# Attention and quantised feed-forward on eight cores: row preparation of the feed-forward in another stage, and a first stage in batches of four row tiles

## What was changed

The feed-forward's rows are no longer prepared in the first stage. In the pipeline, two tiles ahead of their use, a row tile is loaded again from the input, normalised on ScalarE with a scale that was computed once for all 16 tiles, multiplied and shifted on GpSimd, scaled and rounded, and then transposed by two DMA transposes straight into the tile that TensorE reads. The store of these rows to HBM, their load and their TensorE transposes are gone.

The first stage goes in eight batches of four row tiles. The small operations of the normalisation are done for four tiles at once, placed between the evictions by a list of slots. It has eight row buffers in place of four, six banks for products in place of four, its own order of loads, and the casts of Wk and Wq to bf16 are on GpSimd, in place of VectorE. The stores of the queries are issued by GpSimd.

```diff
@@ first stage: loads, casts
-            x = [sb(es_a, f"x{i}", [128, H], F32) for i in range(4)]
+            x = [sb(es_a, f"x{i}", [128, H], F32) for i in range(8)]
+            PB, TB = pb[0:6], pb[6:8]
...
+                    load_x(0)
+                    load_x(1)
+                    e.dma_start(out=identb[:], in_=d["ident_b"]).then_inc(a_c, 16)
+                    load_x(2)
+                    load_x(3)
+                    load_wk(0)
+                    load_wk(1)
...
+                    load_x(4)
+                    load_wq(0)
+                    load_x(5)
+                    load_wq(1)
...
+                    for pi in range(8):
+                        e.wait_ge(a_wk[pi], 16)
+                        e.tensor_copy(wk[:, pi * 1024:(pi + 1) * 1024], stage_k(pi)).then_inc(a_wkc, 1)
                     for pi in range(8):
+                        e.wait_ge(a_wq[pi], 16)
+                        e.tensor_copy(wq[:, pi * 1024:(pi + 1) * 1024], stage_q(pi)).then_inc(a_wqc, 1)
@@ first stage: TensorE
-                    e.wait_ge(a_c, 64)
+                    e.wait_ge(a_c, 16)
                     for t in range(4):
                         xn_transposes(t)
-                    for n in range(32):
-                        product(n, 0, wk, a_wkc)
-                        if n + 4 < NT_K:
-                            xn_transposes(n + 4)
-                        product(n, 1, wk, a_wkc)
-                        if n < 16:
-                            product(n, 0, wq, a_wqc)
-                            product(n, 1, wq, a_wqc)
-                            xq_transposes(n)
+                    for g in range(8):
+                        for s in range(banks(g)):
+                            product(g, s)
+                            if s in TR_SLOTS[g]:
+                                xn_transposes(4 * g + 4 + TR_SLOTS[g].index(s))
@@ first stage: VectorE
+                    for g in range(8):
+                        for s in range(banks(g)):
+                            evict(g, s)
+                            t = stat_tile(g, s)
+                            if t is not None:
+                                row_stats(t)
+                            b = norm_batch(g, s)
+                            if b is not None:
+                                norm_rin(4 * b, 4)
+                            b = norm_batch(g, s - 1) if s else None
+                            if b is not None:
+                                norm_bias(4 * b, 4, b + 2)
@@ pipeline: the DMA queue
-                            src = q_d[t] if t < 16 else xq_d[t - 16]
-                            e.dma_start(out=tin[t % 2][:], in_=src).then_inc(p_in[t % 2], 16)
+                            e.dma_start(out=tin[t % 2][:], in_=q_d[t]).then_inc(p_in[t % 2], 16)
...
+                        if 16 <= i + 2 < 32:
+                            t = i + 2
+                            e.wait_ge(p_f, 8 * i + 8)
+                            e.wait_ge(p_cx, t - 15)
+                            for h in range(2):
+                                e.dma_start_transpose(
+                                    out=tin[t % 2][:, h * 512:(h + 1) * 512].rearrange("p (s q) -> p s q", s=4),
+                                    in_=xqb[t % 2][:, h * 512:(h + 1) * 512]).then_inc(p_in[t % 2], 16)
@@ pipeline: GpSimd
+                    for f in range(16):
+                        e.wait_ge(p_ln, f + 1)
+                        e.tensor_tensor(out=l2[f % 2], in0=l2[f % 2], in1=gamma, op=ALU.mult).then_inc(p_gm, 1)
+                        e.wait_ge(p_gm, f + 1)
+                        e.tensor_tensor(out=l2[f % 2], in0=l2[f % 2], in1=beta, op=ALU.add).then_inc(p_bt, 1)
+                        if f + 2 < 16:
+                            e.wait_ge(p_qx, f + 1)
+                            load_row(f + 2)
@@ pipeline: VectorE, after the eviction of chunk c
+                            if 16 <= i + 2 < 32:
+                                if c == (4 if i < 16 else 3):
+                                    row_scale(i + 2)
+                                if c == (5 if i < 16 else 4):
+                                    row_centre(i + 2)
@@ pipeline: ScalarE, feed-forward tiles
                             for c in range(4):
                                 quant(i, c)
                             if i == 16:
                                 out_evict(15)
+                            if i + 2 < 32:
+                                row_norm(i + 2)
                             for c in range(8):
...
                                 if i + 1 < 32:
                                     gelu(i + 1, c)
+                                if c == 3 and i + 2 < 32:
+                                    row_round(i + 2)
```

More of the change, by code:

```diff
@@ L33 @@
 MV = 0
[L34 to L52, removed]
+RSD = 64
+NMR = 96
+RS2 = 128
+NM2 = 144
+RIN = 160
+W2A, W2B = 192, 208
+A127 = 224
+RQ = 240
+C0 = 256
+MAGP = 260
+EB = 262
+QM = 264
+LS = 265
+RL = 266
+TOT = 268
+MW = 270
+SW = 272
+HM, HA = 274, 275
+SX2 = 276
+SC2 = 278
+AMX = 280
+SX = 282
+TR_SLOTS = ((11, 12, 13, 14), (9, 11, 12, 14), (9, 11, 12, 14), (9, 11, 12, 14),
+            (1, 3, 4, 6), (1, 3, 4, 6), (1, 3, 4, 6), ())
+STAT_SLOTS = ((4, 5, 6, 7), (0, 1, 2, 3, 7, 9, 11), (0, 4, 6, 8, 10), (0, 2, 4, 6, 10, 12),
+              (0, 1, 4, 6), (0, 2), (), ())
+NORM_SLOTS = ((8,), (4,), (1, 11), (7,), (2,), (3,), (), ())
 ABS_STEP = (1, 1, 2, 2, 2, 2, 2, 1)
@@ L127, in build_nc, with mv, mean, var @@
             wq = big1[:, 24576:32768]
-            gamma = big0[:, 20480:22528].bitcast(F32)
-            beta = big0[:, 22528:24576].bitcast(F32)
-            ln2 = [big0[:, 24576 + i * 2048:24576 + (i + 1) * 2048].bitcast(F32) for i in range(4)]
             qst_v = qst[:].rearrange("p (t f) -> p t f", t=4)
[L133 to L136, removed]
+            def mv(t, n):
+                return st[:, MV + 2 * t:MV + 2 * (t + n)].rearrange("p (t s) -> p t s", s=2)
+            def mean(t, n):
+                return mv(t, n)[:, :, 0]
+            def var(t, n):
+                return mv(t, n)[:, :, 1]
+            PB, TB = pb[0:6], pb[6:8]
+            a_c = sem("a_identity_loaded")
+            a_b = sem("a_biases_loaded")
+            a_x = [sem(f"a_x_loaded{i}") for i in range(8)]
             a_wk = [sem(f"a_wk_loaded{i}") for i in range(8)]
@@ L216, in _, with load_tab @@
-                    e.wait_ge(a_xsp[0], 16 * 8)
-                    e.wait_ge(a_xsp[1], 16 * 8)
+                        if 8 <= t < 12 and t % 4 >= 2:
+                            e.wait_ge(a_xnv, t - 9)
+                        elif 8 <= t:
+                            e.wait_ge(a_xn, applied(t - 8))
+                        e.dma_start(out=x[t % 8][:], in_=d["x_keys"][t * 128:(t + 1) * 128, :]).then_inc(a_x[t % 8], 16)
+                    def load_tab(g, b):
+                        if g:
+                            e.wait_ge(a_ev, bank0(g) - 8 + 2 * b + 2)
+                        e.dma_start(out=tab[b][:], in_=d["rope_c"][4 * g + b]).then_inc(a_tab[b], 16)
@@ new lines, in _ @@
+                    load_wk(1)
+                    e.dma_start(out=bk[:], in_=d["bk_c"]).then_inc(a_b, 16)
+                    load_tab(0, 0)
+                    load_wk(2)
+                    load_wk(3)
+                    load_tab(0, 1)
+                    load_wk(4)
+                    load_wk(5)
+                    load_tab(0, 2)
+                    load_wk(6)
+                    load_wk(7)
+                    load_tab(0, 3)
+                    e.dma_start(out=bq[:], in_=d["bq_c"]).then_inc(a_b, 16)
@@ new lines, in _ @@
+                    load_x(4)
+                    load_wq(0)
+                    load_x(5)
+                    load_wq(1)
+                    load_x(6)
+                    load_wq(2)
+                    load_x(7)
+                    for pi in range(3, 8):
+                        load_wq(pi)
+                    for t in range(8, 12):
+                        load_x(t)
+                    for g in range(7):
+                        if 1 <= g <= 2:
+                            for j in range(4):
+                                load_x(12 + 4 * g + j)
+                        for b in range(4):
+                            if g == 0:
+                                load_x(12 + b)
+                            load_tab(g + 1, b)
+                            if 2 <= g <= 3:
+                                load_x(16 + 4 * g + b)
@@ new lines, in _ @@
+                @blk.gpsimd
+                def _(e):
+                    for pi in range(8):
+                        e.wait_ge(a_wk[pi], 16)
+                        e.tensor_copy(wk[:, pi * 1024:(pi + 1) * 1024], stage_k(pi)).then_inc(a_wkc, 1)
+                    for pi in range(8):
+                        e.wait_ge(a_wq[pi], 16)
+                        e.tensor_copy(wq[:, pi * 1024:(pi + 1) * 1024], stage_q(pi)).then_inc(a_wqc, 1)
+                    for g in range(4):
```

(140 more changed lines are left out.)

294 lines of the change are left out of this document (80 added, 214 removed).

## The program it belongs to

```python
def layernorm0(x):                      # no gain, no shift
    return (x - mean(x)) / sqrt(var(x) + 1e-5)
xn = layernorm0(x)                      # x: 4 x 4096 x 1024
# attention: one head of 1024; the table t is applied to q and k
q, k, v = xn @ Wq.T + bq, xn @ Wk.T + bk, xn @ Wv.T + bv
q, k = q * t + rotate(q) * t, k * t + rotate(k) * t
att = softmax(q @ k.T / sqrt(512)) @ v
# feed-forward: 1024 -> 4096 -> 1024, 8-bit rows, weights in {-1, 0, 1}
h = layernorm(xn) * gamma + beta
h = gelu(qlinear(h, w1, b1))            # rows: round(h * 127 / max|h|)
ffn = qlinear(h, w2, b2)                # weights: round(w / mean|w|), clipped
out = x + att + ffn
```

## The kernel as it stood

| what | us |
|---|---|
| median of 3 runs (lowest, highest) | 1306.54 (1291.3, 1373.31) |
| the profiled execution's own time | 1283.51 |
| its span, slowest core (fastest core) | 1281.9 (1268.7) |
| TensorE matmuls busy in that span | 1162.5 (91%) |
| VectorE busy | 745.6 (58%) |
| ScalarE busy | 451.6 (35%) |
| GpSimd busy | 200.7 (16%) |

### Its profile

The page is one execution under the profiler, slowest core; times in us unless marked ns, Lnnn a source line. Parts: engine busy times, 40 slices in busy tenths (PEclk is TensorE's granted clock), DMA queues, the critical chain, the costliest instruction groups (busy, mean ns, idle before and its releaser), DMA issues.

```text
span 1281.9 us, 19038 instructions; the slowest of 8 cores (1268.7 to 1281.9 us)
## 1 busy us (share of the span) xinstructions
PE 1162.5 (91%) x5634; PEld 532.9 (42%) x5634; DVE 745.6 (58%) x1493; ACT 451.6 (35%) x755; POOL 200.7 (16%) x249
## 2 busy tenths in 40 slices
PE   0288999897999999999999999989999999999997
PEld 0134444342444444444444444434444444444443
DVE  2788886632345444777777772445555445555542
ACT  1445664412344433221222122323443333443332
POOL 1444520003012112222232220000000000000000
PEclk9979999998999999999999999989999999999999
DMA  8534555429599999999999977473333432333433
GB/s 283 178 99 124 151 179 171 148 75 255 99 271 285 270 240 287 231 237 218 239 242 237 239 187 242 102 182 83 79 85 89 107 80 74 83 86 87 91 91 83
DMA packets 202726, 211.07 MB, mean 165 GB/s; under 512 B 146816, under 2 KB 155008, under 8 KB 202624
## 3 DMA queue, kind: packets, MB, share of 16 engines
q1 hardware_dynamic: 179680, 129.10, 39.9%
q0 software_dynamic: 22944, 80.75, 22.7%
HBM read 142.68 MB, written 33.55 MB: 137 GB/s over the span
## 4 chain that ended last, share of the span: by engine, by line
PE 58%; DMA 8%; DVE 4%; issue 4%; ACT 2%; SPq 0%; DVEq 0%; POOL 0%; ACTq 0%; POOLq 0%
PE pb L634 28%; PE pb L618 27%; DMA stg<-w_c 4%; PE pb L655 3%; DMA w1q_sp<-stg 2%; DMA pt<-pr 2%; ACT pr L874 1%; DVE fb L697 1%; DVE stg L772 1%; DVE stg L767 1%; DMA xr<-b_bc 1%; ACT ob L884 0%; ACT stg L903 0%; SPq L545 0%; PE pb L646 0%
## 5 line engine op out<-in xcount | busy, mean ns | idle before, releaser
L634 PE MATMUL pb<-big,pt 128*128 128x512 bf16 (+1 forms) x2048 | 477.6, 382 | 12.7 <-DMA pt<-pr 12.7
L618 PE MATMUL pb<-big,tin 128*128 128x512 bf16 (+1 forms) x2048 | 481.3, 383 | 3.8 <-DVE fb L697 2.7
L634 PEld LDWEIGHTS pb<-big,pt 128*128 128x128 bf16 x2048 | 201.3, 98 | 258.1 <-issue 19.6
L618 PEld LDWEIGHTS pb<-big,tin 128*128 128x128 bf16 x2048 | 201.3, 99 | 246.8 <-issue 13.3
L720 DVE SCALAR_TENSOR_TENSOR fb<-pb,st,big 128x512 f32<-128x512 f32 x128 | 96.1, 751 | 193.1 <-PE pb L618 186.4
L874 ACT ACTIVATE pr<-fb,st 128x512 bf16<-128x512 f32 x128 | 90.6, 710 | 256.0 <-DVE st L705 255.8
L895 ACT ACTIVATE fb<-fb 128x512 f32<-128x512 f32 x128 | 80.3, 628 | 258.4 <-DVE fb L720 258.4
L697 DVE TENSOR_SCALAR_CACHE_REDUCE fb<-pb 128x512 f32<-128x512 f32 x128 | 87.6, 687 | 106.2 <-PE pb L618 95.8
L249 PE MATMUL pb<-xnT,wk 128*128 128x512 bf16 x512 | 122.3, 389 | 2.0 <-ACT xnT L398 2.0
L584 POOL DMA_DIRECT2D stg<-w_c x128 | 69.9, 547 | 306.1 <-DVE stg L772 135.5
L890 ACT ACTIVATE pr<-fb,st 128x512 f16<-128x512 f32 x128 | 93.5, 800 | 28.1 <-DVE st L742 28.1
(11 more groups left out here) (71 smaller groups left out, 763.2 us busy)
## 6 DMA issues: line engine op xcount, KB each, us to landing
stg<-w_c POOLq DMA_DIRECT2D x128, 512.0 KB, 6.2
x<-x_keys SPq DMA_DIRECT2D x32, 512.0 KB, 4.6
tab<-rope_c SPq DMA_DIRECT2D x32, 256.0 KB, 4.9
xr<-x_keys SPq DMA_DIRECT2D x16, 512.0 KB, 6.5
partial<-xr SPq DMA_DIRECT2D x16, 512.0 KB, 5.7
xr<-partial SPq DMA_DIRECT2D x16, 512.0 KB, 4.3
out<-xr SPq DMA_DIRECT2D x16, 512.0 KB, 3.1
big<-wk_c SPq DMA_DIRECT2D x8, 512.0 KB, 18.1
```

Source lines behind the costliest of these rows:

```text
L618: mm = e.matmul(FB[k % 4][:], tin[t % 2][:, j * 128:(j + 1) * 128], (big0[:, c * 4096 + j * 512:c * 4096 + (j + 1) * 512] if t < 16 else w ...
L634: mm = e.matmul(OB[h][:], pt[:, c * 512 + s * 128:c * 512 + (s + 1) * 128], (big1[:, c * 4096 + s * 1024 + h * 512:c * 4096 + s * 1024 + ( ...
```

## Timing with the edit

New time over old: 0.9476, so faster.

The kernel after takes 1229.62 us (median of 4 runs) against 1303.33 us before (4 runs). The ratio is 0.9476, with a 95% interval of 0.9349 to 0.9603. In some executions of either kernel the cores of one die ran at a lower granted clock (1350.75 us after, 1373.31 before); the medians are of all four, the ratio leaves such slow ones out. The profiled execution took 1224.23 us, its span is 1222.7 us on the slowest core, 59.2 us less than the span before.

The account below looks back on a forecast made before the run. TensorE was taken to bound the kernel, idling in the first stage and gapless afterwards. Removing 84 us at most, less waits that remain, nets about -52; with 5 us perhaps lost crossing, profiled 1283.5 becomes about 1237, median 1246, range 1222 to 1279.

Parts of the forecast that it names:

- Net about -52 us: First stage: predicted net change after subtracting what must remain from the 84 us removed at most, most of it on the path.
- 32 us of waits that must remain: First stage: an estimated 20 us of start plus some 12 us of query products waiting for weights.
- 84 that go: First stage, removed at most: 42.2 us waiting for normalised rows, 31.9 for one constant, 9.8 of TensorE transposes.
- 20 us for the start: Start of first stage: estimated time to load, normalise and transpose four row tiles before the first product.
- 12 for the weights of the first queries: First batch: 13 MB up to the last of Wq take 48 us, so query products wait some 12 us more.
- 42.2 us of waiting for ScalarE's normalisation: First stage: TensorE's wait for normalised rows, to go as four row tiles share one chain and eight buffers run ahead.
- TensorE stays full: Feed-forward: row work issued two tiles ahead on half idle engines was expected to leave TensorE full in tiles of about 27 us.
- The rival: Pipeline: row chain blocks VectorE and ScalarE, 15 tiles lose 4.8 us each, 72 us, ending near 1326; slower by over 2% 0.06.
- The crossing may lose 5 us: Passage from attention to feed-forward: the row work moved into the pipeline may cost 5 us there.

## Review

### Why the prediction was right, and where its sum was off

The forecast was 1246 us, in a range of 1222 to 1279; it came out at 1229.6. Direction and range held. The sum behind it goes by the profiled execution, 1283.5 us to about 1237, which is a gain of 46.5 us; there it was 59.3. The first stage gained 23 us more than forecast and the crossing cost 7 us more, so that the total is this close is in part luck: the two misses have opposite signs.

**The main cause.** The gain is the first stage, which became 75.3 us shorter (282.5 to 207.2). Of that, 42.4 us come with the row work's leaving: with it taken out of the kernel before and put nowhere, the pipeline begins at 240.1 us. The larger part of these, 26.4 us, comes from the 32 GpSimd passes alone: with only those left out the pipeline began at 256.1 us. The passes held VectorE, whose casts of 0.69 us took 2.03 and whose products of single columns took 0.89 in place of 0.16 us, and the normalised rows that TensorE waited for stood behind these: ScalarE, which makes them, waited 40.8 us for these products, and 17.3 without the passes. TensorE's waits fell by 21.6 us with the passes, and its busy time by 4.8, at a higher granted clock. The other 16.0 us of the row work are about its transposes on TensorE (9.8) and 7.4 us less of waiting. A further 4.4 us are the constant that is no longer queued behind the weights, once the row work is gone (moved alone, in the kernel before, it gained 14.6). The last 28.5 us are the batches, with the order of the loads and the deeper row buffers: the start up to the second four tiles is 18.5 us shorter, where tiles went one at a time and the sixth row tile was queued behind Wq, and at the end of the stage TensorE no longer waits 0.87 us for the chain of each tile, some 10 us. These last two are read from traces of the kernel without row work and with the early constant, not from a run each.

**"Net about -52 us" in the first stage: the term that was mis-sized.** It takes 32 us of waits that must remain off 84 that go. Three things were off in it. First, the waits that remain: 20 us for the start, which it gives as an estimate without its working, and 12 for the weights of the first queries. The start was as estimated: the first product came at 21.0 us. The 12 us didn't come, though the weights were no earlier than it said: the cast of the last piece of Wq began at 49.1 us, where 48 had been forecast for its load. The query products took each piece as it was ready, with transposes between them, and TensorE waited only 1.5 us for casts of Wq. All waits of the stage together are 20.4 us. Second, and smaller, 6.0 us of waits before, for casts of Wq and for the copies of transposed rows, were not counted among those that go. Third, the price of a waiting TensorE was counted as idle time alone. Before, from 50 to 100 us its granted clock was 0.80 and 0.86 of full speed, after a stretch in which it was nearly idle; after, it was 1.00 there. The same 768 products became 8.7 us shorter, about 7 of them in that stretch. With the transposes gone (9.8 us) and the waits down from 80.1 to 20.4, this makes 78 us; such rows overlap a little, and the stage measured 75.3.

**Why the rows came late** was half in the prediction. It read 42.2 us of waiting for ScalarE's normalisation as a chain that was too long. With the GpSimd passes alone left out, 25.5 us of this wait stayed: that is the chain. The other 16.7 us were VectorE, held by GpSimd, for which there was a sign: casts of Wk and Wq, the same operation on the same shape, took 1.22 and 2.03 us on the mean.

**"TensorE stays full" in the feed-forward: right.** The part from the first product with W2 to the end took 434.4 us before and 432.0 after, and 431.7 in the kernel after with no row work in the pipeline. The rival, that each of 15 tiles loses the 4.8 us of its GpSimd passes, didn't come about, though the hold did: VectorE's centring of 128x512 took 0.60 us on the mean in place of 0.29, as some wait out a GpSimd pass. There it stood off the path, as TensorE was busy 100 of 100 us. (The rival's 1326 us don't follow from the forecast: 72 us more than 1246 are 1318.)

**"The crossing may lose 5 us": too small.** It took 59.1 us against 47.4 before and 44.1 with no row work in the pipeline. The forecast counted engines, which are half idle there. What was short was a place in an in-order list: a wait for the first prepared row tile, put ahead of the loads of W1, held back those, and behind them a store and the transposes that TensorE needed next. With five of the eight chunks of W1 issued ahead of that wait the crossing took 51.6 us. The other 7.5 us were not split by a run; in the traces they are 3.8 us of standing still and 3.7 us of products at a lower granted clock (0.93 against 1.00). Of the standing still, 2.2 us are a copy on VectorE that came later; the rest stays open.

### What to carry to other kernels

Before an engine's busy time is added up, compare the mean of each of its operations with the fastest of the same form: a group whose mean is far above that may be held by another engine, and the holder can cost the path time though it is idle for most of the stage. Here 32 passes on an engine that was busy 78 of 282.5 us cost 26.4 us. Work that is moved under a full TensorE costs little on half idle engines, but each wait that comes with it takes a place in an in-order list; look at what stands behind that place, the large loads and the stores above all. And where TensorE starts late or stutters, look at the granted clock of the products that follow, and count what they lose too.

### What the runs showed of the hardware

A GpSimd pass of 2.35 us over 128x1024 f32 held some of VectorE's operations until it ended: in the kernel before its f32-to-bf16 casts and even a product of two 128x1 columns (up to 2.25 us for 0.16), in the kernel after its f16-to-bf16 centring. Maxima were not held: in the kernel after those over 128x512 took 0.67 us beside a pass and 0.68 elsewhere. Nor were the statistics of the rows in the kernel before, with 0.68 us either way. In the feed-forward of the kernel after, timeline:

```profile
898.60 2.34 POOL L641 TENSOR_TENSOR stg<-stg 128x1024 f32<-128x1024 f32 x1 [15.20 <-ACT stg L980]
...
898.80 2.49 DVE L816 TENSOR_SCALAR pr<-pr 128x512 bf16<-128x512 f16 x2
```

The two centrings, 0.48 us where nothing holds them, end 0.35 us behind the pass.
